# Expert and shared FFN rows centred where they are made, and a last stage of squares, POOL powers and one DVE step a chunk

## The diff under test

The scale of the shared rows and of the expert rows is multiplied by -1/256. Their ACT copies also sum each row, and a second step (on ACT for shared rows, on DVE for expert rows) multiplies by -256 and adds the sum, which leaves the row centred; the store and the indirect add wait for it. In the last stage the first group's variance is still made by DVE statistics; for the other seven groups ACT squares the rows with a row sum. POOL makes the power for each group, and DVE makes `cs * rstd + cx` in one step a chunk. The POOL shift, the ACT normalisation and the adds on POOL are gone. Declarations are left out.

```diff
@@ -452,7 +453,7 @@
 
-                sp.wait_ge(piece_free, unit * PIECES + 9 + i)
+                sp.wait_ge(y_centred, unit * 2 + i + 1)
                 sp.dma_start(shared_d[bass.ds(unit * 2 * C + i * C, C), :], ysh[:, :]).then_inc(shared_out, 16)
@@ -524,8 +525,7 @@
             for g in range(SEQS):
-                sp.wait_ge(c_done, 2 * g + 2)
-                sp.wait_ge(c_done2, 2 * g + 2)
+                sp.wait_ge(c_done, 4 * g + 4)
                 sp.dma_start(outf[g * 4 * C:(g + 1) * 4 * C, :].rearrange(four, p=P), cs[:, g * 4:g * 4 + 4, :]).then_inc(c_out, 16)
@@ -906,7 +906,9 @@
                     act.wait_ge(shared_out, (unit * 2 + p - 7) * 16)
-                    nc.scalar.activation(ysh[:, :], FB[p % 2][:, 0:D], ACT.Copy, scale=s(C_FD)).then_inc(piece_free, 1)
+                    nc.scalar.activation(ysh[:, :], FB[p % 2][:, 0:D], ACT.Copy, scale=s(C_FD), accum_out=y_mean).then_inc(piece_free, 1)
+                    act.wait_ge(piece_free, unit * PIECES + p + 1)
+                    nc.scalar.activation(ysh[:, :], ysh[:, :], ACT.Identity, scale=-float(D), bias=y_mean).then_inc(y_centred, 1)
 
@@ -1088,18 +1090,20 @@
                         act.wait_ge(added[i % 2], 16 * (half_of(j, i, m) - 2))
-                    nc.scalar.activation(res[(i - 2) % 4][:, :], FB[i % 2][:, 0:D], ACT.Copy,
-                                         scale=scale_of[:, bass.ds(j - 2, 1)]).then_inc(res_copied, 1)
+                    k = (i - 2) % 4
+                    nc.scalar.activation(res[k][:, :], FB[i % 2][:, 0:D], ACT.Copy, scale=scale_of[:, bass.ds(j - 2, 1)],
+                                         accum_out=res_mean[:, k:k + 1]).then_inc(res_copied, 1)
 
...
 
-            for g in range(SEQS):
-                act.wait_ge(c_shift, g + 1)
+            for g in range(1, SEQS):
+                act.wait_ge(c_in[g % 4], 16 * (g // 4 + 1))
+                if g >= 2:
+                    act.wait_ge(c_squared, 4 * g - 4)
                 for q in range(4):
-                    z = cs[:, g * 4 + q, :]
-                    nc.scalar.activation(z, z, ACT.Identity, scale=cr[:, 4 * g + q, 1:2], bias=cr[:, 4 * g + q, 3:4])\
-                        .then_inc(c_norm, 1)
+                    squares = eg[:, q // 2, q % 2 * D:(q % 2 + 1) * D]
+                    nc.scalar.activation(squares, cs[:, g * 4 + q, :], ACT.Square, accum_out=cr[:, 4 * g + q, 2:3]).then_inc(c_squared, 1)
 
@@ -1344,7 +1348,7 @@
                     link(6, nc.vector.tensor_tensor(e[:, 3:4], e[:, 1:2], e[:, 1:2], ALU.mult))
-                    link(7, nc.vector.scalar_tensor_tensor(e[:, 3:4], e[:, 3:4], 2.0 ** 61, e[:, 1:2], ALU.mult, ALU.mult))
+                    link(7, nc.vector.scalar_tensor_tensor(e[:, 3:4], e[:, 3:4], -2.0 ** 61 / D, e[:, 1:2], ALU.mult, ALU.mult))
                     nc.vector.tensor_copy(exp_scale[:, bass.ds(b, 1), :], e[:, 0:4].unsqueeze(1)).then_inc(exp_scaled, 1)
@@ -1451,7 +1455,7 @@
                           (C_FU, rp[:, 2:3], 2.0 ** -27))
-                    chain(nc.vector.scalar_tensor_tensor(s(C_FD), s(T1_), 2.0 ** -11, pw[:, 2:3], ALU.mult, ALU.mult))
+                    chain(nc.vector.scalar_tensor_tensor(s(C_FD), s(T1_), -2.0 ** -11 / D, pw[:, 2:3], ALU.mult, ALU.mult))
                     dve.sem_inc(set_scaled, 1)
@@ -1552,28 +1556,27 @@
                     weigh(j + 2, i + 2, m)
+                if has(j, -2):
+                    k = (i - 2) % 4
+                    dve.wait_ge(res_copied, j - 1)
+                    nc.vector.tensor_scalar(res[k][:, :], res[k][:, :], -float(D), res_mean[:, k:k + 1], ALU.mult, ALU.add)\
+                        .then_inc(res_centred, 1)
 
...
 
-            def residual(g):
-                for q in (0, 1):
-                    dve.wait_ge(c_norm, g * 4 + q + 1)
-                    nc.vector.tensor_tensor(cs[:, g * 4 + q, :], cs[:, g * 4 + q, :], cx[:, g * 4 + q, :], ALU.add).then_inc(c_done2, 1)
-
+            dve.wait_ge(c_in[0], 16)
+            for q in range(4):
+                nc.vector.bn_stats(cst[:, q, :], cs[:, q, :]).then_inc(c_stats, 1)
+            dve.wait_ge(c_stats, 4)
+            alone(dve)
+            for q in range(4):
+                nc.vector.bn_aggr(cmv[:, q, :], cst[:, q, :]).then_inc(c_mv, 1)
             dve.wait_ge(known_in, 16 * SEQS)
             for g in range(SEQS):
-                dve.wait_ge(c_in[g % 4], 16 * (g // 4 + 1))
-                for q in range(4):
-                    nc.vector.bn_stats(cst[:, 4 * g + q, :], cs[:, g * 4 + q, :]).then_inc(c_stats, 1)
-                dve.wait_ge(c_stats, g * 4 + 4)
-                alone(dve)
-                for q in range(4):
-                    nc.vector.bn_aggr(cmv[:, 4 * g + q, :], cst[:, 4 * g + q, :]).then_inc(c_mv, 1)
-                if g >= 2:
-                    residual(g - 2)
-            residual(SEQS - 2)
-            residual(SEQS - 1)
+                dve.wait_ge(c_rstd, g + 1)
+                for q in range(4 * g, 4 * g + 4):
+                    nc.vector.scalar_tensor_tensor(cs[:, q, :], cs[:, q, :], cr[:, q, 1:2], cx[:, q, :], ALU.mult, ALU.add).then_inc(c_done, 1)
 
@@ -1690,7 +1693,7 @@
                     k = (i - 3) % 4
-                    pool.wait_ge(res_copied, j - 2)
+                    pool.wait_ge(res_centred, j - 2)
                     pool.wait_ge(sidx_in[k], 16 * ((m if not isinstance(j, int) else j // 4) + (i - 3) // 4 + 1))
@@ -1709,26 +1712,17 @@
 
-            def residual_pool(g):
-                for q in (2, 3):
-                    pool.wait_ge(c_norm, g * 4 + q + 1)
-                    nc.gpsimd.tensor_tensor(cs[:, g * 4 + q, :], cs[:, g * 4 + q, :], cx[:, g * 4 + q, :], ALU.add).then_inc(c_done, 1)
-
-            pool.wait_ge(known_in, 16 * SEQS)
             for g in range(SEQS):
                 at_g = slice(4 * g, 4 * g + 4)
-                pool.wait_ge(c_mv, g * 4 + 4)
-                alone(pool)
-                nc.gpsimd.tensor_scalar(cr[:, at_g, 0], cmv[:, at_g, 1], LN_EPS, None, ALU.add).then_inc(c_var, 1)
-                nc.gpsimd.tensor_scalar(cr[:, at_g, 2], cmv[:, at_g, 0], -1.0, None, ALU.mult).then_inc(c_var, 1)
-                pool.wait_ge(c_var, g * 2 + 1)
+                if g == 0:
+                    pool.wait_ge(c_mv, 4)
+                    alone(pool)
+                    nc.gpsimd.tensor_scalar(cr[:, at_g, 0], cmv[:, at_g, 1], LN_EPS, None, ALU.add).then_inc(c_var, 1)
+                else:
+                    pool.wait_ge(c_squared, 4 * g)
+                    nc.gpsimd.tensor_scalar(cr[:, at_g, 0], cr[:, at_g, 2], 1.0 / D, LN_EPS, ALU.mult, ALU.add).then_inc(c_var, 1)
+                pool.wait_ge(c_var, g + 1)
                 nc.gpsimd.tensor_tensor(cr[:, at_g, 1], cr[:, at_g, 0], mhalf[:, 0:4], ALU.pow).then_inc(c_rstd, 1)
-                pool.wait_ge(c_var, g * 2 + 2)
-                pool.wait_ge(c_rstd, g + 1)
-                nc.gpsimd.tensor_tensor(cr[:, at_g, 3], cr[:, at_g, 2], cr[:, at_g, 1], ALU.mult).then_inc(c_shift, 1)
-                if g:
-                    residual_pool(g - 1)
-            residual_pool(SEQS - 1)
 
```

More of the change, by code:

```diff
@@ L204, in layer_kernel @@
         x1_out, rows_out = sem("x1_out"), sem("rows_out")
-        shared_out = sem("shared_out")
+        shared_out, y_centred, res_centred = sem("shared_out"), sem("y_centred"), sem("res_centred")
         piece_ready, piece_act, piece_free, act_hi, act_lo = (sem("piece_ready"), sem("piece_act"),
@@ L229, in layer_kernel @@
         c_in = [sem(f"c_in{i}") for i in range(4)]
-        c_stats, c_mv, c_var, c_rstd, c_shift, c_norm, c_done, c_done2 = (sem("c_stats"), sem("c_mv"), sem("c_var"),
-            sem("c_rstd"), sem("c_shift"), sem("c_norm"), sem("c_done"), sem("c_done2"))
+        c_stats, c_mv, c_squared, c_var, c_rstd, c_done = (sem("c_stats"), sem("c_mv"), sem("c_squared"), sem("c_var"),
+            sem("c_rstd"), sem("c_done"))
         passed = [sem("passed_dve"), sem("passed_pool")]
@@ L280, in layer_kernel @@
         ssum, smean, srms = small[:, 32:48], small[:, 48:64], small[:, 64:80]
+        y_mean = small[:, 90:91]
         mhalf = k32("mhalf")
@@ L299, in layer_kernel @@
         eaT = sb("eaT", [P, 2, 2, INTER // P, C], F16)
-        res = [sb(f"res{i}", [P, D]) for i in range(4)]
+        res, res_mean = [sb(f"res{i}", [P, D]) for i in range(4)], sb("res_mean", [P, 4])
         cst, cmv, cr = sb("cst", [P, CHUNKS, 6]), sb("cmv", [P, CHUNKS, 2]), sb("cr", [P, CHUNKS, 4])
```

## The program it belongs to

```python
# x: (8, 512, 256), float32
x = x + layernorm(attention(layernorm(x)))
x = x + layernorm(ffn(layernorm(x)))          # the part that the change touches
# layernorm(z) = (z - mean(z)) / sqrt(var(z) + 1e-5), over the 256 columns, no weights
# ffn(h): router, top 2 of 8 experts by softmax of their logits
#   combined = sum over the 2 experts of score * (silu(h @ w1_gate) * (h @ w1_up)) @ w2
#   shared   = silu(h @ w_gate) * (h @ w_up) @ w_down
#   return combined + shared
```

## The kernel as it stood

| what | before |
|---|---|
| median of 3 runs | 1002.97 us (1000.88 to 1003.39) |
| the profiled execution's own time, and its span | 1004.12 us, 1002.0 us |
| granted TensorE clock, mean | 0.955 |
| busy share PE, DVE, ACT, POOL | 89%, 67%, 56%, 58% |
| ACT copy of the shared rows, with scale (L909) | 477 ns, 32 times |
| ACT copy of an expert tile, with scale (L1091) | 473 ns, 71 times |
| POOL power of four values a row (L1725), last group | 1.03 us |
| DVE statistics of one chunk (L1568) | 408 ns |
| DVE scale and multiply 128x256, from PSUM (L1192) | 478 ns |

### One profiled run, no edit

The page is one execution under the profiler, slowest core; times in us unless marked ns, Lnnn a source line. Parts: engine busy times, 40 slices in busy tenths (PEclk is TensorE's granted clock), DMA queues, the critical chain, the costliest instruction groups (busy, mean ns, idle before and its releaser), DMA issues. The chain is left out here.

```text
span 1002.0 us, 27637 instructions
## 1 busy us (share of the span) xinstructions
PE 888.5 (89%) x7892; PEld 634.5 (63%) x7893; DVE 668.1 (67%) x1876; ACT 559.0 (56%) x1123; POOL 582.6 (58%) x580
## 2 busy tenths in 40 slices
PE   3676999999999999999999977899999999999910
PEld 1344777767767767777777756566666666666610
DVE  4678889898888888888988875344444444444445
ACT  3656767667667667666676633344444444444424
POOL 2344656757667676577677653355555555555447
PEclk9777999999999999999999989999999999999965
DMA  8112213222213222233132211563434343434374
GB/s 311 49 38 65 80 59 93 84 72 92 80 53 85 78 68 74 68 79 94 42 100 77 68 39 28 141 138 57 61 55 61 55 63 53 60 55 60 41 191 165
DMA packets 84532, 80.97 MB, mean 81 GB/s; under 512 B 29168, under 2 KB 77440, under 8 KB 84320
## 3 DMA queue, kind: packets, MB, share of 16 engines
q1 hardware_dynamic: 68768, 61.56, 21.1%
q0 software_dynamic: 15712, 18.76, 11.8%
HBM read 54.06 MB, written 27.30 MB: 81 GB/s over the span
## 5 line engine op out<-in xcount | busy, mean ns | idle before, releaser
L541 PE MATMUL bank<-w1s,eT 128*128 x852 | 195.5, 379 | 3.5 <-DVE eT L1525 3.5
L541 PE MATMUL bank<-rT,wF 128*128 128x256 f16 x1536 | 186.2, 274 | 2.0 <-DVE sg L1192 1.8
L1704 POOL DMA_INDIRECT shared_d<-res,sidx x71 | 112.9, 1590 | 120.2 <-DMA shared_d<-res,sidx 105.3
L1544 DVE SCALAR_TENSOR_TENSOR eg<-bank,exp_scale,eg 128x512 f32<-128x512 f32 x71 | 53.3, 751 | 168.4 <-PE bank L541 164.8
L541 PEld LDWEIGHTS bank<-rT,wF 128*128 128x128 f16 x1536 | 144.7, 98 | 26.7 <-DVE sg L1192 4.9
L541 PEld LDWEIGHTS bank<-w1s,eT 128*128 128x128 f16 x852 | 83.2, 98 | 89.4 <-issue 4.2
L541 PE MATMUL bank<-w2s,eaT 128*128 x852 | 104.7, 273 | 0.5 <-issue 0.5
L541 PE MATMUL bank<-wA,xT 128*128 128x512 f16 x384 | 99.6, 399 | 4.9 <-DVE wA L1168 4.9
L1277 DVE SCALAR_TENSOR_TENSOR sd<-bank,sc,c 128x512 f32<-128x512 f32 x128 | 91.3, 745 | 17.5 <-PE bank L639 17.3
L1623 POOL TENSOR_TENSOR rcs<-qk,c 128x1024 f32<-128x1024 f32 x32 | 75.6, 2362 | 42.2 <-ACT qk L1004 42.1
L541 PE MATMUL bank<-wF,aT 128*128 128x256 f16 x768 | 93.2, 281 | 7.4 <-DVE aT L1183 6.4
(11 more groups left out here) (201 smaller groups left out, 1680.6 us busy)
## 6 DMA issues: line engine op xcount, KB each, us to landing
stage<-in_L_ffn_w SPq DMA_DIRECT2D x48, 512.0 KB, 3.7
xin<-in_L_attn_x SPq DMA_DIRECT2D x32, 128.0 KB, 2.9
res_d<-x SPq DMA_DIRECT2D x32, 128.0 KB, 2.2
rows_d<-rows SPq DMA_DIRECT2D x32, 128.0 KB, 1.8
shared_d<-ysh SPq DMA_DIRECT2D x32, 128.0 KB, 2.3
cx<-res_d SPq DMA_DIRECT2D x8, 512.0 KB, 4.4
cs<-shared_d SPq DMA_DIRECT2D x8, 512.0 KB, 6.0
out<-cs SPq DMA_DIRECT2D x8, 512.0 KB, 2.9
```

The source lines that it names most:

```text
L541: last = nc.tensor.matmul(bank, left, right, start=i == 0, stop=i == len(steps) - 1)
L1544: nc.vector.scalar_tensor_tensor(eg[:, i % 2, :], (A1, A3)[i % 2][:, :], exp_scale[:, bass.ds(e, 1), 2:3].rearrange("p a b -> p (a b)"), e ...
L1704: nc.gpsimd.indirect_dma_start(out=shared_d[:, :], in_=res[k][:, :], in_offset=None, out_offset=bass.IndirectOffsetOnAxis(ap=sidx[k][:, 0: ...
```

## Forecast, written ahead of the run

The prediction took ACT squares and, nearly equally, transfers to bound the last stage, and PE, busy above 90%, the shared FFN: 1003 - 11 (last stage) + 4 (shared FFN) = 996 us, range 990 to 1002.

## Measured

Run time went down by 0.59%.

The changed kernel takes 998.3 us (median of 9 runs, 992.98 to 999.72) against 1002.65 us before (9 runs, 1000.88 to 1003.87). The ratio is 0.9941 with a 95% interval of 0.9926 to 0.9956, so 0.4 to 0.7% faster. The profiled execution took 998.37 us with a span of 996.4 us; before, 1004.12 and 1002.0 us. The likeliest time of the forecast was 996 us.

A forecast was written before the change was run, and what follows sets the result against it.

The forecast's parts named there:

- The last stage would gain 11 us: Last stage, first sum rows at 967.15 us to the end: span's end at 991 us, 11 us less than before.
- the ring over ACT, DVE and POOL: Old last stage: four ACT normalisations, residual add shared by DVE and POOL, four small POOL steps; 3.41 us per four-chunk group.
- The squares: Last stage, seven groups on ACT: 0.5 us a chunk, 2.0 us a group, ending at 982.8 us.
- The transfers: Last stage: 8.39 MB at about 350 GB/s are 24 us from 965.5, so nearly the same end, 989.5 us.
- The centring of shared rows on ACT would cost 4 us of PE in the shared FFN: Shared FFN, 32 chunks: about 0.8 us each on ACT, 26 us in all, mostly absorbed, 4 us put onto PE.
- mostly waiting for PE: Shared FFN: ACT idles for a third of the stage, mostly waiting for PE, so most added work is absorbed.
- The centring of expert rows would cost nothing: Expert tiles: idle ACT after the scale copy and DVE waiting over 2 us a tile for PE make centring free.
- 0.7 us of idle ACT: Expert tiles: the scale copy on ACT was said to be followed by 0.7 us of idle time.
- The way to the other side: Shared FFN: half of 26 us or more stalls PE, 13 to 16 us lost, kernel 1005 to 1008; slower overall 0.09.

## Afterwards

### Why the prediction was right in time and wrong about where the loss is

- **The last stage would gain 11 us.** It gained 12.5 us (38.8 us from the first load's issue to the end, 26.3 us after), and with nothing else changed the kernel took 990.13 us against 1001.72, 11.6 us less. The mechanism was as forecast: the ring over ACT, DVE and POOL, 3.41 us a group, is replaced by squares on ACT at 1.79 us a group. The squares were over-sized in the forecast (2.0 us a group), since the accumulator reads hide almost wholly beside the squares. The transfers, forecast at 350 GB/s throughout, ran at about 350 while loads were under way and at about 385 in the stores behind them.
- **The centring of shared rows on ACT would cost 4 us of PE in the shared FFN, spread over the stage.** This step failed in place and in kind. Up to the 28th of the 32 shared copies three profiled kernels with the shared centring were 0.4 to 1.1 us behind three without it, at the same granted clock of 1.00 since 120 us. The added ACT work is 0.8 us a chunk, 26 us in all, and ACT's idle time takes nearly all of it. That idle time was not mostly waiting for PE, as forecast: before the change, from 120 to 600 us, the waits listed for ACT were 81 us for PE and 73 us for DVE. The profiled kernels differ by another 2.5 us before the first expert matmul (512 against 509.6 us), but that goes with the granted clock from 590 to 606 us, 0.79 against 0.89 and 1.00, and the kernel before the change is among the slower ones.
- **What the forecast left out is the main cause of the difference between the 12 us won and the 4 to 6 us measured: the hand-over to the expert tiles.** At that place in the program the last two shared chunks share one buffer, so copy, centring, store and its landing, copy and centring stand in one chain in front of the first expert silu and row copy on ACT. In the profile of the change that chain was 3.4 us longer, PE stood idle for 5.08 us instead of 1.70, and the clock fell to 1.2 GHz, so that twelve matmuls took 4.95 instead of 2.76 us: 5.55 us in a stretch that used to take 8.8 us. With two buffers, and every centring kept, the same stretch took 8.30 us and the kernel 991.25 us, against 998.3 us (ratios to the kernel before of 0.990 and 0.9941). With the shared centring left out it took 990.4 us. Of the 7 us between these medians the profiles put 6.1 on the hand-over; how the clock ahead of it fell out in the runs that were not profiled is not known.
- **The store in that chain was late behind another transfer, towards which the centring moves it.** In all six profiles a transfer of 16 KB on a queue that the profile calls instruction begins 1.77 to 2.64 us after the second-last shared copy. Where it began 1.28 to 1.59 us after the issue of the store, in four profiles, the store landed within 1.8 us. Where it began 1.02 and 0.67 us after it, in the change and in the kernel with two buffers, the store took 3.90 and 3.24 us. The centring puts off the store by 0.64 us, towards that transfer: two of the three profiles with shared centring have the late store, and none of the three without it. With two buffers nothing waits for it.
- **The centring of expert rows would cost nothing.** It costs little: between the third tile and the last stage three profiles with it took 325.5 to 325.6 us and three without it 324.9 to 325.2, so 0.2 to 0.7 us for 71 tiles. (The 0.7 us of idle ACT that the forecast put behind the scale copy stand in front of it; behind it are 0.8 to 0.9 us.) Taking it out alone left the kernel at 997.33 us.
- **The forecast time of 996 us was close by luck:** the loss in the hand-over, which it did not name, happened to be near to the 4 us that it put on the shared FFN.
- **The way to the other side, 13 us or more of stalls in the shared FFN, did not happen.** ACT's load there costs PE about 1 us at most.

The late store can be seen in the DMA view of the change, 626 to 641 us in 40 slices, which shows most of the chunk moved by 632.0 and a remainder from 633.1 to 634.3:

```profile
GB/s 0 186 164 0 164 175 11 0 0 0 0 0 0 0 205 167 0 0 0 8 8 5 0 0 0 0 0 0 300 49 0 2 1 0 1 14 126 126 295 369
```

The remainder (8, 8 and 5 GB/s in slices of 0.375 us) is about 8 KB, a sixteenth of the 128 KB, and its eight packets run one after another, which fits a single one of the 16 DMA engines. The view from 631.55 to 632.00 us names what else had been started:

```profile
q1 hardware_dynamic: 103, 0.09, 59.2%
q8 instruction: 1, 0.02, 23.2%
```

This one packet of 16 KB begins at 631.59 us; 23.2% of 16 engines for 0.45 us are 1.67 us of one engine, to 633.26. The first packet of the remainder begins at 633.24. The Trainium skill, in "DMA: Bandwidth & Descriptors", "Anatomy of one DMA — SWDGE (gpsimd) path", says of transfers that GpSimd issues that the semaphore fires only once the last byte is confirmed in the target memory. This store is issued by SyncE, and its trace shows the same order, as the next copy on ACT starts at 634.55, behind the last slice with traffic.

Left open is how often the late store happens in the runs of the change, and whether it makes their wide spread (992.98 to 999.72 us); six profiles of single runs cannot say. Nor was it tried what sets the clock from 590 to 606 us.

### What to carry to other kernels

Added work on an engine with idle time was cheap inside the steady stage here (1 us of 26), and dear in the few microseconds where one stage hands over to the next: look there for a chain of copy, store and copy through one buffer, in front of the next stage's first work in an engine's program. A second buffer for that one tile, a kilobyte a partition, gave back about as much as the whole centring had lost. Where PE is made to wait at such a place, count the slower matmuls behind the gap as well as the gap. And compare the granted clock of two profiles stretch by stretch before a difference of 2 or 3 us between them is put down to the edit.

### What the runs showed of the hardware

- In front of expert matmuls, PE gaps of 1.10, 1.17, 1.67 and 1.70 us left twelve of them at 2.76 us; gaps of 2.89 and 5.08 us were followed by 4.45 and 4.95 us, at a granted clock of 0.59 and 0.53.
- The same stretch of 573 to 602 us took 24.9, 25.9 and 27.3 us in profiles whose granted clock from 590 to 606 us was 1.00, 0.89 and 0.79, in kernels with and without the added work.
- A sum taken along with an ACT square over 128x256 adds an accumulator read recorded at 187 ns, but the squares still start 0.40 to 0.41 us apart, hardly more than the 0.40 us that one of them is recorded at.
- In the last stage of the change 512 KB transfers ran at 334 to 385 GB/s, mostly about 350, up to 983 us, while loads were under way, and at 370 to 388 GB/s from 984 to 993 us, where nearly all of the traffic is stores (the last load landed at 985.3).
- A 16 KB packet on the queue called instruction took 1.67 us, and the last 8 KB of a 128 KB store went behind it: the store took 3.90 us instead of 1.7.
